# Attention: another place in ScalarE's order for the probabilities' high half, and in GpSimd's for the sum of queries

**Trace summary.** The page is one execution under the profiler, slowest core; times in us unless marked ns, Lnnn a source line. Parts: engine busy times, 40 slices in busy tenths (PEclk is TensorE's granted clock), DMA queues, the critical chain, the costliest instruction groups (busy, mean ns, idle before and its releaser), DMA issues. The chain is left out here.

```text
span 638.6 us, 13183 instructions
## 1 busy us (share of the span) xinstructions
PE 573.0 (90%) x4160; PEld 376.4 (59%) x4160; DVE 428.4 (67%) x856; ACT 459.3 (72%) x1733; POOL 371.5 (58%) x361
## 2 busy tenths in 40 slices
PE   8989999779899899899899899899898799898985
PEld 3454665446666666666666666666666546464644
DVE  6737644566676676676676676676676677869595
ACT  4746645678888888888888888888888546464644
POOL 3311101577898898898898898898898410011032
PEclk9989999899999999999999999999999999898989
DMA  9996631013233223223223223233224330020203
GB/s 295 224 183 77 66 41 22 9 35 75 51 59 75 49 58 74 49 58 74 49 58 74 49 58 74 49 59 73 49 52 67 64 107 2 2 34 0 34 1 67
DMA packets 96206, 41.39 MB, mean 65 GB/s; under 512 B 83888, under 2 KB 91056, under 8 KB 96048
## 3 DMA queue, kind: packets, MB, share of 16 engines
q1 hardware_dynamic: 91664, 31.05, 22.7%
q0 software_dynamic: 4512, 9.96, 11.2%
HBM read 22.91 MB, written 3.67 MB: 42 GB/s over the span
## 5 line engine op out<-in xcount | busy, mean ns | idle before, releaser
L687 PE MATMUL outb<-wo,cT 128*128 128x256 f16 x768 | 94.5, 273 | 3.6 <-DVE cT L902 3.1
L672 PE MATMUL proj<-wq,xnT 128*128 128x512 f16 x384 | 95.5, 385 | 0.6 <-PEq L286 0.6
L1035 POOL TENSOR_TENSOR pr<-pr,rden 128x512 f32<-128x512 f32 x64 | 66.7, 1042 | 45.8 <-DVE rden L932 45.8
L832 ACT ACTIVATE pr<-score_k,nmax 128x128 f32<-128x128 f32 x256 | 92.2, 400 | 1.0 <-DVE nmax L907 1.0
L687 PEld LDWEIGHTS outb<-wo,cT 128*128 128x128 f16 x768 | 73.7, 98 | 25.6 <-DVE cT L902 11.2
L1019 POOL TENSOR_TENSOR m<-m,l1xn 128x512 f32<-128x512 f32 x64 | 81.5, 1274 | 5.5 <-DVE l1xn L891 5.5
L805 ACT ACTIVATE hdnT<-pr 128x512 f16<-128x512 f32 x64 | 40.2, 628 | 49.0 <-POOL pr L1035 48.9
L1030 POOL TENSOR_TENSOR hdnT<-pr,hdnT 128x512 f16<-128x512 f32 x64 | 74.1, 1158 | 1.5 <-ACT hdnT L805 1.5
L817 ACT ACTIVATE sq<-proj 128x128 bf16<-128x128 f32 x256 | 67.2, 279 | 9.7 <-PE proj L672 8.7
L1022 POOL TENSOR_TENSOR m<-m,ss 128x512 f32<-128x512 f32 x64 | 66.6, 1041 | 9.5 <-POOL m L1019 0.5
L913 DVE TENSOR_TENSOR qT<-turn_q,qT 128x512 f16<-128x512 f32 x64 | 43.9, 686 | 37.5 <-ACT qT L810 37.5
(11 more groups left out here) (173 smaller groups left out, 1211.4 us busy)
## 6 DMA issues: line engine op xcount, KB each, us to landing
vwin<-vown SPq DMA_DIRECT2D x32, 128.0 KB, 2.6
x_sb<-in_x SPq DMA_DIRECT2D x4, 512.0 KB, 6.8
wq<-in_wq POOLq DMA_DIRECT2D x4, 512.0 KB, 9.2
wo<-in_wo POOLq DMA_DIRECT2D x4, 512.0 KB, 11.2
wf<-in_wf POOLq DMA_DIRECT2D x4, 512.0 KB, 9.7
kT<-kT SPq DMA_DIRECT2D x14, 128.0 KB, 2.9
x<-x_sb SPq DMA_DIRECT2D x3, 512.0 KB, 4.8
x<-y POOLq DMA_DIRECT2D x6, 256.0 KB, 5.0
```

Of the source, the lines that this page charges most:

```text
L672: mm = e.matmul(bk[:, :], k.xnT[:, xs, kd, tokens(u)], w[:, ws, kd, cols], start=(kd == 0 and i == 0), stop=(kd == KD - 1 and i == 2))
L687: mm = e.matmul(out_b[u.b][:, 0:D], cT[:, cs, h].rearrange("p w q -> p (w q)"), k.wo[:, ws, u.g * G + h, :], start=(u.g == 0 and h == 0 an ...
L832: ex = nc.scalar.activation(pr[:, u.par, i, :], score_b[:, i * P:(i + 1) * P], ACT.Exp, bias=nmax[:, u.g, i:i + 1], accum_out=den[:, u.g, ...
L1035: nc.gpsimd.tensor_tensor(pr[:, u.par], pr[:, u.par], rden[:, u.g].unsqueeze(2).broadcast_to([P, 4, P]), ALU.mult).then_inc(normed, 1)
```

**Starting point.**

| what | value |
|---|---|
| median of 3 runs | 638.72 us |
| profiled execution, its own time / span | 640.36 us / 638.6 us |
| TensorE busy | 573.0 us (90%) |
| ScalarE busy | 459.3 us (72%) |
| VectorE busy | 428.4 us (67%) |
| GpSimd busy | 371.5 us (58%) |
| 200 to 300 us (attention), busy: TensorE, VectorE, ScalarE, GpSimd | 92.39, 68.79, 85.16, 86.91 us |

**Reference program.**

```python
B, T, D = 2, 1024, 256            # H, Hkv, Dh = 16, 4, 128; WINDOW = 64
xn = _layernorm(x)
q = rms_norm(xn @ Wq.T);  k = rms_norm(xn @ Wk.T);  v = xn @ Wv.T
q = (q * cos + rotate_half(q) * sin) * Dh ** -0.5
k = k * cos + rotate_half(k) * sin
scores = where(0 <= t - s <= WINDOW, q @ k.T, -max)
out = (softmax(scores) @ v) @ Wo.T
x = x + out * silu(ffn0(xn))
...
# then a second layer: linear attention with running sums, gated by a second feed-forward network
```

**Change tried.** On ScalarE the high half of the probabilities (`SPLIT`) moves from behind the context's copy to behind the squares, so the order in a step is: context's copy, queries' high half (`TURN`), squares (`PROJ`), probabilities' high half (`SPLIT`), keys' copy (`KEYS`), exponentials (`SCORE`). On GpSimd the helper that added and scaled is cut in two: the order was low half, normalisation, sum, scaling, and is low half, sum of the queries, normalisation, scaling. The keys' sum and scaling stay together.

```diff
--- before.py
+++ after.py
@@ -796,13 +796,6 @@
 
                         s.wait_ge(ctx_done, u.n + 1)
                         nc.scalar.activation(cT[:, HI], ctx_view, ACT.Copy).then_inc(c_hi, 1)
-                    u = unit(j, l, SPLIT, part)
-                    if u:
-
-                        s.wait_ge(normed, u.n + 1)
-                        if not (isinstance(u.n, int) and u.n < 2):
-                            s.wait_ge(p_turn[u.par], turned(u) - 16)
-                        nc.scalar.activation(prow[:, u.par, HI], pr[:, u.par], ACT.Copy).then_inc(p_hi, 1)
                     u = unit(j, l, TURN, part)
                     if u:
 
@@ -816,6 +809,13 @@
                         for h in range(G):
                             r = nc.scalar.activation(sq[:, u.par, h], bk[:, h * DH:(h + 1) * DH], ACT.Square, accum_out=ss[:, u.g, h:h + 1])
                         r.then_inc(q_sq, 1)
+                    u = unit(j, l, SPLIT, part)
+                    if u:
+
+                        s.wait_ge(normed, u.n + 1)
+                        if not (isinstance(u.n, int) and u.n < 2):
+                            s.wait_ge(p_turn[u.par], turned(u) - 16)
+                        nc.scalar.activation(prow[:, u.par, HI], pr[:, u.par], ACT.Copy).then_inc(p_hi, 1)
                     t = own(j, l, KEYS, part)
                     if t:
 
@@ -1014,9 +1014,12 @@
                     nc.gpsimd.memset(kT[:, b, 0, :, :, 0:BLK], 0.0).then_inc(zeroed, 1)
                     nc.gpsimd.memset(vown[:, b, 1], 0.0).then_inc(x_added, 1)
 
-                def normalise(first, second, sums, chain, scaled, n, done):
+                def add(first, second, chain):
 
                     nc.gpsimd.tensor_tensor(first, first, second, ALU.add).then_inc(chain, 1)
+
+                def scale(first, sums, chain, scaled, n, done):
+
                     p.wait_ge(scaled, n + 1)
                     p.wait_ge(chain, n + 1)
                     nc.gpsimd.tensor_tensor(first.rearrange("p (h d) -> p h d", d=DH), first.rearrange("p (h d) -> p h d", d=DH),
@@ -1028,6 +1031,11 @@
 
                         p.wait_ge(p_hi, u.n + 1)
                         nc.gpsimd.tensor_tensor(prow[:, u.par, LO], pr[:, u.par], prow[:, u.par, HI], ALU.subtract).then_inc(p_lo, 1)
+                    u = unit(j, l, PROJ, part)
+                    if u:
+
+                        p.wait_ge(q_rot, u.n + 1)
+                        add(m1[:, u.g], m2[:, u.par], q_chain)
                     u = unit(j, l, SCORE, part)
                     if u:
 
@@ -1036,14 +1044,13 @@
                                                 ALU.mult).then_inc(normed, 1)
                     u = unit(j, l, PROJ, part)
                     if u:
-
-                        p.wait_ge(q_rot, u.n + 1)
-                        normalise(m1[:, u.g], m2[:, u.par], ss[:, u.g], q_chain, q_scale, u.n, q_ready)
+                        scale(m1[:, u.g], ss[:, u.g], q_chain, q_scale, u.n, q_ready)
                     t = own(j, l, 0, part)
                     if t:
 
                         p.wait_ge(k_rot, t.tile + 1)
-                        normalise(km1[:, :], km2[:, :], kss[:, :], k_chain, k_scale, t.tile, k_ready)
+                        add(km1[:, :], km2[:, :], k_chain)
+                        scale(km1[:, :], kss[:, :], k_chain, k_scale, t.tile, k_ready)
                     u = unit(j, l, GATE, part)
                     if u and u.g == HKV - 1:
```

**Effect.** Run time went up by 1.7%.

| | before | after |
|---|---|---|
| median of the timed runs | 637.6 us (633.22 to 640.58, 4 runs) | 648.45 us (646.95 to 648.95, 4 runs) |
| ratio, 95% interval | | 1.0172 [1.0108, 1.0236] |
| span of the profiled execution | 638.6 us | 645.1 us |

The kernel became 1.7% slower. The four executions before are the three behind the median further up and one more. In the timelines after, the split of the probabilities is L818, the squares L810, GpSimd's low half L1033 and its normalisation L1043; TensorE's lines are the same as before.

A forecast was written before the change was run, and what follows sets the result against it. The prediction took the loop through the single score bank to pace the attention stage, with TensorE filling two steps in four. Terms 0.55, 0.13 twice and 0 made 0.8 us per four units, sixteen times +13: 651.5 us, range 643 to 659.

The forecast's parts named there:

- The plain step: Attention stage, step without keys' copy or extra projection: split enters the score loop, adding 0.55 us, 5.51 to 6.06 us.
- The two steps that TensorE fills: Attention stage, steps of 5.93 us each without a TensorE wait: the longer loop of 6.06 just exceeds them, +0.13 each.
- The step with the keys' copy: Attention stage: late normalisation holds the squares back today about as long as the split will, so change 0.
- ScalarE's wait for the normalisation: The split's wait for GpSimd in the attention stage, 48.9 us in all, goes but mostly becomes waiting for the projection.
- The prediction's rival: Attention stage: late normalisation paces most steps; its wait and half of 31.7 us go, about 622 us; over 1% faster 0.06.
- GpSimd's new order: Attention stage: keeps the addition out of the wait for reciprocals, but GpSimd isn't in the loop afterwards; brings nothing.
- The sum: Whole attention stage: the step terms make 0.8 us per four units, sixteen times, +13 us.

**Why the prediction was right.**

The main cause is the place of the split (the copy of the probabilities' high half) on ScalarE. The attention stage is paced by a loop through the one score bank: scores, transposes and query projection on TensorE, squares and exponentials on ScalarE, next scores. The change put the split between squares and exponentials, inside this loop. Where the loop alone sets the pace, this costs 0.52 us a step; over four steps it costs 0.77 us, because other steps had slack. With ScalarE's new order alone the kernel took 649.35 us, as with the whole change (648.45); with the split put behind the exponentials, all else as changed, it took 635.37; with a second copy of the same size beside it, 687.48, and each step grew by another 0.51 us.

A step goes from one opening of the score bank to the next. They come in fours: a plain step, a step with the keys' copy (ScalarE also copies the transposed keys), and two steps that TensorE fills with the projection of keys or values. Step by step the prediction said:

- **The plain step goes from 5.51 to 6.06 us.** It measured 6.04. The split was taken at 0.55 us, a choice somewhat below its recorded duration of 0.63 for which no row was given; the exponentials start 0.52 us after it, though it is recorded with 0.64. The Trainium skill, "ScalarE: Activation LUTs", section "What ACT_TABLE_LOAD costs", gives an ACTIVATE with immediate scale and bias 186 ns and 0.833 ns an element, and says that such instructions overlap by about 93 ns when back to back; an estimate from it for 512 elements is 0.61 us and 0.52 to the next start, and the trace agrees to within 0.03 us.
- **The two steps that TensorE fills grow by 0.13 us each.** Before, 5.96 and 5.89; after, 6.10 and 6.02: the loop of about 6.04 has passed TensorE's own work.
- **The step with the keys' copy stays.** 6.51 us after, 6.53 to 6.63 before (the first one, at a lower clock, aside). Before, the squares stood behind the split's wait for GpSimd's normalisation and started 3.44 us after the score at 308.95; after, they start with the projection's end, 2.82 us after the score at 314.46. The split takes 0.52 of the 0.62 us won. With the split behind the exponentials the same step took 6.18 us.

```profile
312.39 0.27 ACT L817 ACTIVATE sq<-proj 128x128 bf16<-128x128 f32 x1
```

```profile
317.28 0.28 ACT L810 ACTIVATE sq<-proj 128x128 bf16<-128x128 f32 x1 [0.70 <-PE proj L672]
```

- **ScalarE's wait for the normalisation mostly turns into waiting for the projection.** It turned into other waits, but only half into this one. The wait was 48.9 us and is 1.6; the squares' wait for the projection rose from 8.7 to 36.8, and the wait of the queries' high half for their transposes, which the prediction left out, from 2.1 to 31.5. In all ScalarE waits for these three 59.7 us before and 69.9 after. Here the engine that waited less for one thing waited longer for the next, so the wait that disappeared was worth no more than the 0.62 us in the step with the keys' copy. The prediction's rival, that the late normalisation sets the pace in most steps and the time falls to about 622 us, falls with this.
- **GpSimd's new order brings nothing.** The stretch from first to last score was 386.1 us with it and 385.8 without. It isn't harmless in itself: alone, with ScalarE's old order, it gave 672.83 us. The sum there stands before the normalisation and waits for the rotation, and the split and the squares stand behind the normalisation. The Trainium skill, "PSUM — Partial Sum Buffer", section "Engine vs sequencer instructions", says that the queues of ScalarE, VectorE and GpSimd are strictly first in, first out; that kernel's trace agrees: the reciprocals were done at 414.47, the normalisation started at 415.69, right behind the sum.
- **The sum is +13 us.** That was somewhat large. The 0.8 us per four units measured 0.77 in the mean of the fourteen groups from the second to the fifteenth (334.54 us before, 345.28 after, from the rows below), 10.7 us in all. The last three steps gave 0.6, as the last group is not complete. The first four gave only 0.06, and that is the clock's doing: two of them did grow from 5.5 to 6.03 us, but the step with the keys' copy fell from 7.66 to 6.51, because in the execution profiled before it ran at a granted clock of 0.78 (query projection 2.29 us) and after at 1.00 (1.46 us). Before that step TensorE had idled 2.07 us in the one and 0.70 in the other; what made the clock fall isn't shown. So the stretch grew by 11.4 us; the median of the timed runs grew by 10.9.

The first scores of the kernel before, the projection in the fourth step and the end of the fifteenth group, then the same of the kernel after, in the timeline of TensorE:

```profile
122.64 0.38 PE L719 MATMUL score_k<-mask_sb,identb_sb 128*128 128x512 bf16 x1 [3.62 <-DVE kT L918]
...
140.53 0.38 PE L719 MATMUL score_k<-mask_sb,identb_sb 128*128 128x512 bf16 x1 [2.07 <-ACT pr L832]
...
142.69 2.29 PE L672 MATMUL proj<-wq,xnT 128*128 128x512 f16 x6
...
148.19 0.38 PE L719 MATMUL score_k<-mask_sb,identb_sb 128*128 128x512 bf16 x1 [0.81 <-ACT pr L832]
...
482.73 0.38 PE L719 MATMUL score_k<-mask_sb,identb_sb 128*128 128x512 bf16 x1 [1.15 <-ACT pr L832]
```

```profile
122.77 0.58 PE L719 MATMUL score_k<-mask_sb,identb_sb 128*128 128x512 bf16 x1 [3.62 <-DVE kT L918]
...
141.87 0.38 PE L719 MATMUL score_k<-mask_sb,identb_sb 128*128 128x512 bf16 x1 [0.70 <-ACT pr L832]
...
143.19 1.46 PE L672 MATMUL proj<-wq,xnT 128*128 128x512 f16 x6
...
148.38 0.38 PE L719 MATMUL score_k<-mask_sb,identb_sb 128*128 128x512 bf16 x1 [1.33 <-ACT pr L832]
...
493.66 0.38 PE L719 MATMUL score_k<-mask_sb,identb_sb 128*128 128x512 bf16 x1 [1.33 <-ACT pr L832]
```

The first four steps take 25.55 us before and 25.61 after.

**What to carry to other kernels.**

Where engines work in order and a buffer is single, find the loop that goes from one use of the buffer to its next, and write down its terms; an operation moved into it costs its start-to-start time in every round that the loop paces, whatever the idle share of its engine (0.52 us in the plain step here, 0.51 in every step for a second copy), and less where another engine's work was longer (about 0.15 us in the steps that TensorE filled). Moving it out gave 13 us back here. A long wait in front of an operation (48.9 us here) is no measure of what moving the operation brings: look at what the engine will wait for next (here the transposes and the projection, 57.5 us more). And an order on one engine is good or bad only together with the order of the engines that wait for it: GpSimd's new order cost 33 us with ScalarE's old order and nothing with the new one.

**What was not expected.**

GpSimd's new order alone, with the sum ahead of the normalisation and ScalarE's old order, was estimated at +16 us and measured 672.83 us against 639.28, over 33 us. The estimate followed the delay once around: 0.8 us in the step with the keys' copy and 0.4 in the next. The trace shows it going further: 7.30 and 6.91 us in these two, where before had 6.53 to 6.63 and about 5.92, and up to 6.13 in the plain step, where before had 5.51. The late split also delays the squares, and with them the rotation that the next sum waits for. And the split behind the exponentials brought a new wait that had been 0.6 us in all before: TensorE's context waited 21.6 us in all for the transposing DMA. In one step looked at, 0.98 us of this wait cost about 0.2 by an estimate, because the next score had to wait for the exponentials anyway; what it costs over the whole stage isn't shown.
